# Adjacency masks on GpSimd, rows by transposes, diagonal blocks through ScalarE in a four-layer graph kernel

## The chip, the cores and the metric

The kernel runs on one core of a Trainium2 chip. The metric is the device time of one execution in microseconds (us). Four compute engines work side by side, each through its own instructions in order: TensorE (PE; PEld is its weight load), VectorE (DVE), ScalarE (ACT) and GpSimd (POOL). SyncE (SP) issues the DMAs. They meet through semaphores.

## The reference

For each of 16 graphs of 1024 nodes with 256 features and a dense adjacency `adj`, four layers follow, each with a residual and a layer norm:

```python
x = layernorm(x + L0(x, adj))   # graph convolution on 25 nodes
z = x @ W.T + bW                # layer 1: attention
e = ai + aj.T ; e = where(e >= 0, e, 0.2 * e)
att = softmax(concat([where(adj > 0, e, -9e15), -1e9]))[:, :n]
x = layernorm(x + att @ z)
x = layernorm(x + relu(((1 + eps) * x + adj @ x) @ W1 + b1) @ W2 + b2)        # layer 2
h = (eps * x + adj @ x) @ W1 + b1                                             # layer 3
x = layernorm(x + silu(rmsnorm(h)) @ W2 + b2)
```

Everything is 32-bit float. The large products are made of three matmuls each, from a high part (`_hi`) and a rest (`_lo`) of both operands.

## The kernel before

A prologue makes layer 0 of all graphs and prepares the weights. Then one loop runs over the graphs. Nodes lie in eight tiles (`t`, `k`) of 128 rows, and products are made in two halves (`h`) of 512 columns. Every engine has its own function `graph(b, ...)`, whose order is written out by hand; there is no planner. Graphs overlap: while graph `b` is in layers 1 to 3, its functions also finish layer 3 of graph `b - 1` and prepare the attention of graph `b + 1`.

What the change touches:

- **Attention scores.** SyncE loads the adjacency's rows of graph `b + 1` into `att` (`load_row`), four after the first half of layer 1 of graph `b`, four after the second. TensorE spreads the columns `aj` to all partitions (`aj_rows`, L732), VectorE copies them into `aj_row` and `aj_row2`. For each of the eight row tiles VectorE runs `score_mask` (L1333: `att` into `neg_mask`, which lies in `scratch`), then the leaky scores (L1345, from `aj_row2`, `shift` and `aj_row` into `att`), then adds the mask and takes each row's maximum (L1350), with a small `negated_top` (L1357) between. ScalarE takes the exponentials (L989). Later TensorE transposes `att` (`turn_att`, L705) through two banks, ScalarE takes the high part (L951), VectorE the rest (L1242).
- **Columns of the adjacency.** For layers 2 and 3 the plain adjacency is turned as well (`turn_col`, L719). For its diagonal blocks POOL has added `cI2` before. ScalarE takes the high part (`turn_col_hi`, L957), VectorE the rest (`turn_col_lo`, L1252). Layer 3 needs another diagonal: VectorE writes the block plus `gapI` into `diag3`, which lies in `hid` (L1251), ahead of its subtraction. `diag_hi` (L981, ScalarE) and `diag_lo` (L1166, POOL) later put these blocks into `mt_hi` and `mt_lo`.
- **The row of layer 3's norm.** `rms_row` (L846) spreads the factors `rms` over a bank as `aj_rows` does. VectorE's `scale_hidden` (L1394) reads it; ScalarE's `silu` and `tile_hi` and a subtraction into `hid_lo` (L1161 on POOL, L1382 on VectorE) follow, and `second_step3` (L819) multiplies.
- **Layer norm.** VectorE's `statistics` (L1294 to L1302) leaves the variance in `ve`, POOL takes the power -0.5 (`rstd_of`, L1131), VectorE normalizes (L1309), ScalarE takes `x_hi` (L985), POOL `x_lo` (L1136), and TensorE's next aggregation (L754 to L756) waits for `x_lo`. POOL also adds biases (`add_covered_bias`, L1147; `add_bias`, L1142).

Of the kernel before, what the change touches and what calls it, by code (L numbers as in the profile page):

```python
# [7 lines left out]
ALU = mybir.AluOpType  # L8
# [442 lines left out]
def layers(nc, sb, sem, banks, ident, ones, WT_hi, WT_lo, W12_hi, W12_lo, W13_hi, W13_lo,  # L451
# [26 lines left out]
    neg_mask = scratch  # L478
# [45 lines left out]
    s_diag = sem("diagonal_added")  # L524
    s_diag_hi, s_diag_lo = sem("layer3_diagonal_hi"), sem("layer3_diagonal_lo")
# [87 lines left out]
    with nc.Block() as block:  # L613
# [81 lines left out]
        def _(pe):  # L695
# [29 lines left out]
            def aj_rows(b, first):  # L725
                pe.wait_ge(s_aj, b + 1)
                for i in range(2):
                    if not first:
                        turn_free(i, turn_aj_use(b))
                    for j in HALF_TILES:  # L730
                        t = 4 * i + j
                        mm = nc.tensor.matmul(turn_bank[i][:, j * P:(j + 1) * P], aj[:, t:t + 1].to_broadcast([P, P]),  # L732
                                              ident[:], start=True, stop=True)
                    mm.then_inc(s_turned[i], 1)
# [103 lines left out]
            def rms_row(b, h):  # L838
                pe.wait_ge(s_rms, half_count(b, h))
                if h == 0:  # L840

                    pe.wait_ge(s_a_lo, DT * agg_count(b, 3, 1) - 1)
                else:
                    pe.wait_ge(s_scaled, hid3_count(b, 0, HT3 - 1))
                for j in HALF_TILES:
                    mm = nc.tensor.matmul(row_bank[:, j * P:(j + 1) * P],  # L846
                                          rms[:, h, j:j + 1].to_broadcast([P, P]), ident[:], start=True, stop=True)
                mm.then_inc(s_rms_row, 1)
# [98 lines left out]
        def _(act):  # L947
# [6 lines left out]
            def turn_col_hi(b, k, h):  # L954
                i = col_bank(k, h)
                act.wait_ge(s_turned[i], turn_col_use(b, k, h) + 1)
                nc.scalar.activation(mt_hi[:, k, half_cols(h)], turn_bank[i][:], ACT.Copy).then_inc(s_turn_hi[i], 1)  # L957
# [18 lines left out]
            def diag_hi(b, h):  # L976

                act.wait_ge(s_agg, DT * agg_count(b, 2, h))
                for k in (4 * h + 2, 4 * h + 3):
                    act.wait_ge(s_turn_free[col_bank(k, h)], turn_col_use(b, k, h) + 1)  # L980
                nc.scalar.activation(diag_blocks(mt_hi, h), diag3[:, 4 * h:4 * h + 4, :], ACT.Copy).then_inc(s_diag_hi, 1)  # L981
# [145 lines left out]
        def _(pool):  # L1127
# [15 lines left out]

            def add_covered_bias(b, t, buf):
# [28 lines left out]
            def graph(b, buf, first, last):  # L1173
# [50 lines left out]
            for h in range(2):  # L1224
                rstd_of(0, 0, h)
            for t in range(NT):
# [10 lines left out]
        def _(dve):  # L1237
# [7 lines left out]
            def turn_col_lo(b, k, h):  # L1245
                i, cols = col_bank(k, h), half_cols(h)
                dve.wait_ge(s_turn_hi[i], hi_col_use(b, k, h) + 1)
                if k // 4 == h:
                    if b > 0:
                        dve.wait_ge(s_diag_lo, half_count(b - 1, h))  # L1250
                    nc.vector.tensor_tensor(diag3[:, k, :], turn_bank[i][:, k % 4 * P:(k % 4 + 1) * P], gapI[:], ALU.add)  # L1251
# [77 lines left out]
            def score_mask(b, t):  # L1329
                dve.wait_ge(s_att_in[t], (b + 1) * 16)  # L1330
                if t > 0:
                    dve.wait_ge(s_masked, b * NT + t)
                nc.vector.tensor_scalar(neg_mask[:], att[:, t, :], 0.0, MASKED, ALU.is_le, ALU.mult).then_inc(s_mask, 1)  # L1333

            def scores(b, t, masked=False):

                if not masked:
                    score_mask(b, t)
                own = att[:, t, :]
# [4 lines left out]
                dve.wait_ge(s_mask, b * NT + t + 1)  # L1344
                nc.vector.scalar_tensor_tensor(out=own, in0=aj_row2[:], scalar=shift[:, t:t + 1],  # L1345
                                               in1=aj_row[:], op0=ALU.add, op1=ALU.max).then_inc(s_leaky, 1)
                dve.wait_ge(s_leaky, b * NT + t + 1)
                if t > 0 and t != 3:
                    negated_top(b, t - 1)
                nc.vector.tensor_tensor_reduce(out=own, in0=own, in1=neg_mask[:], scale=1.0, scalar=-3.0e38,  # L1350
                                               op0=ALU.add, op1=ALU.max, accum_out=top[:, t:t + 1]).then_inc(s_masked, 1)
                if t == NT - 1:
                    negated_top(b, t)
# [43 lines left out]
            def graph(b, buf, first, last):  # L1397
# [17 lines left out]
                turn_col_lo(b, 5, 0)  # L1415
                if not last:
                    normalize(b + 1, 0, 0, 1 - buf)
                if not first:
                    residual(b - 1, 3, 1, 1 - buf)
                turn_col_lo(b, 6, 0)  # L1420
                if not first:
                    statistics(b - 1, 3, 1, 1 - buf)
# [38 lines left out]
                if not last:  # L1461
                    score_mask(b + 1, 3)
# [6 lines left out]
                if not last:  # L1469
                    score_mask(b + 1, 5)  # L1470
# [89 lines left out]
```

## Time and profile before

| | us |
|---|---|
| median of 3 runs | 2960.78 (2960.55 to 2961.52) |
| the profiled execution's own time | 2959.64 |
| its span in the trace | 2957.8 |
| busy: PE, DVE, ACT, POOL | 2744.2, 2281.0, 1416.0, 1270.1 |

Times in the rows are microseconds from the span's start, "mean ns" is nanoseconds. A timeline row merges like instructions that follow each other: the duration is from the first start to the last end, and `[0.53 <-POOL rstd L1131]` says how long the engine was idle before and which instruction ended that. Ends of matmuls are modelled, so two rows of PE may overlap; the distance of starts is what counts there.

### The profile page before, as it was taken

Reading aid. Unit: us, or ns where it says so; the run is one execution under the profiler, and the core shown is the slowest. Engines: PE = TensorE matmul, PEld = TensorE weight load, DVE = VectorE, ACT = ScalarE, POOL = GpSimd, SP = SyncE. Lnnn points to the kernel's source line nnn. Section 1 sums busy time; section 2 is a strip of 40 time slices with the busy share of each in tenths; the row PEclk is TensorE's granted clock in tenths of the full one; section 3 lists DMA queues with packets and bytes.
Section 4 is the critical chain, followed back from the end, with each engine's and each line's share of the span. In section 5 each row is a group of like instructions: output and inputs, shape, how many; then the busy total and the mean of one; then the engine's idle time right before and its main releaser. Section 6 shows DMA issues by size and latency. Waiting matters only on the chain.

```text
span 2957.8 us, 42083 instructions
## 1 busy us (share of the span) xinstructions
PE 2744.2 (93%) x15050; PEld 2311.4 (78%) x15050; DVE 2281.0 (77%) x4837; ACT 1416.0 (48%) x2644; POOL 1270.1 (43%) x1360
## 2 busy tenths in 40 slices
PE   3819999999999999999999999999999999999997
PEld 3717787878878787888878787887878788887886
DVE  3266889797878879787887979788887978788734
ACT  0223553736464463646456373635546364644624
POOL 1103355444534444444544544453554435444432
PEclk8958999999999999999999999999999999999998
DMA  4024030220404021030403112040402203040200
GB/s 138 1 77 129 1 122 22 71 72 8 136 1 143 1 83 61 29 115 1 143 1 109 35 59 85 1 143 1 143 1 79 65 19 125 1 143 1 62 10 15
DMA packets 205504, 181.10 MB, mean 61 GB/s; under 512 B 17616, under 2 KB 186992, under 8 KB 205296
## 3 DMA queue, kind: packets, MB, share of 16 engines
q1 hardware_dynamic: 197728, 177.06, 18.6%
q10 hardware_dynamic: 7568, 1.34, 0.3%
q8 instruction: 121, 1.98, 0.3%
q14 instruction: 87, 0.71, 0.1%
HBM read 161.17 MB, written 17.19 MB: 60 GB/s over the span
## 4 chain that ended last, share of the span: by engine, by line
DVE 40%; PE 37%; POOL 7%; ACT 6%; issue 5%; DMA 0%; DVEq 0%; SPq 0%; ACTq 0%; POOLq 0%
PE bank L794 12%; PE bank L819 7%; DVE att L1345 4%; PE bank L754 4%; DVE stat L1294 4%; DVE sq_sum L1317 4%; PE bank L756 4%; DVE x_even L1309 4%; PE bank L755 4%; DVE att L1350 4%; DVE x_odd L1309 4%; PE bank L705 3%; POOL rstd L1131 3%; DVE mt_lo L1252 2%; DVE scratch L1333 2%
## 5 line engine op out<-in xcount | busy, mean ns | idle before, releaser
L754 PE MATMUL bank<-mt_hi,x_hi 128*128 128x512 f32 x1536 | 637.3, 415 | 7.8 <-POOL x_lo L1136 6.2
L756 PE MATMUL bank<-mt_hi,x_lo 128*128 128x512 f32 x1536 | 603.4, 393 | 0.0
L755 PE MATMUL bank<-mt_lo,x_hi 128*128 128x512 f32 x1536 | 600.9, 391 | 0.0
L1131 POOL TENSOR_TENSOR rstd<-ve,neg_half 128x4 f32<-128x4 f32 x128 | 144.9, 1132 | 568.9 <-DVE ve L1302 568.9
L754 PEld LDWEIGHTS bank<-mt_hi,x_hi 128*128 128x128 f32 x1536 | 289.7, 189 | 90.4 <-POOL x_lo L1136 20.9
L756 PEld LDWEIGHTS bank<-mt_hi,x_lo 128*128 128x128 f32 x1536 | 289.0, 188 | 64.7
L1378 DVE TENSOR_TENSOR sq_sum<-sq_sum,scratch 128x512 f32<-128x512 f32 x224 | 154.7, 691 | 231.8 <-ACT scratch L1020 231.7
L755 PEld LDWEIGHTS bank<-mt_lo,x_hi 128*128 128x128 f32 x1536 | 290.5, 189 | 48.5
L794 PE MATMUL bank<-a_hi,W_hi 128*128 128x512 f32 x768 | 318.1, 414 | 7.2 <-DVE a_lo L1266 7.2
L819 PE MATMUL bank<-W_hi,hid_hi 128*128 128x256 f32 x1024 | 295.0, 288 | 20.7 <-DVE hid_lo L1382 15.9
L794 PE MATMUL bank<-a_hi,W_lo 128*128 128x512 f32 x768 | 303.9, 396 | 0.0
L794 PE MATMUL bank<-a_lo,W_hi 128*128 128x512 f32 x768 | 303.3, 395 | 0.0
L989 ACT ACTIVATE att<-att,neg_top 128x1024 f32<-128x1024 f32 x128 | 147.3, 1151 | 319.6 <-DVE neg_top L1357 319.2
L957 ACT ACTIVATE mt_hi<-bank 128x512 fp32r<-128x512 f32 x256 | 152.0, 594 | 297.4 <-PE bank L719 295.7
L819 PE MATMUL bank<-W_hi,hid_lo 128*128 128x256 f32 x1024 | 287.1, 280 | 0.0
L819 PE MATMUL bank<-W_lo,hid_hi 128*128 128x256 f32 x1024 | 286.7, 280 | 0.0
L1136 POOL TENSOR_TENSOR x_lo<-x_even,x_hi 128x256 fp32r<-128x256 f32 x192 | 181.6, 960 | 210.3 <-ACT x_hi L985 210.3
L1136 POOL TENSOR_TENSOR x_lo<-x_odd,x_hi 128x256 fp32r<-128x256 f32 x192 | 178.1, 942 | 165.2 <-ACT x_hi L985 165.2
L1011 ACT ACTIVATE hid<-bank,b 128x512 f32<-128x512 f32 x256 | 176.4, 689 | 148.6 <-PE bank L819 103.3
L1025 ACT ACTIVATE hid<-hid 128x512 f32<-128x512 f32 x256 | 160.9, 629 | 144.3 <-DVE hid L1394 142.6
L805 PE MATMUL bank<-W,hid 128*128 128x256 f32 x1024 | 226.2, 379 | 0.0
L819 PEld LDWEIGHTS bank<-W_hi,hid_hi 128*128 128x128 f32 x1024 | 193.8, 189 | 33.1 <-issue 27.5
(149 smaller groups left out, 6231.8 us busy)
## 6 DMA issues: line engine op xcount, KB each, us to landing
att<-in_adj SPq DMA_DIRECT2D x128, 512.0 KB, 7.5
adj_col<-in_adj SPq DMA_DIRECT2D x256, 256.0 KB, 2.9
out<-x_even SPq DMA_DIRECT2D x64, 128.0 KB, 2.7
out<-x_odd SPq DMA_DIRECT2D x64, 128.0 KB, 2.7
x_even<-in_x SPq DMA_DIRECT2D x56, 128.0 KB, 4.7
x_odd<-in_x SPq DMA_DIRECT2D x56, 128.0 KB, 3.7
G<-in_L_gnn_W SPq DMA_DIRECT2D x2, 2560.0 KB, 13.8
W_f<-in_L_gnn_W SPq DMA_DIRECT2D x1, 1024.0 KB, 9.0
```

What stands on the lines that cost most here:

```text
L754: nc.tensor.matmul(dst[:], hi, mt_hi[:, k, cols], start=k == 0, stop=False)
L755: nc.tensor.matmul(dst[:], hi, mt_lo[:, k, cols], start=False, stop=False)
L756: mm = nc.tensor.matmul(dst[:], lo, mt_hi[:, k, cols], start=False, stop=done)
L794: mm = nc.tensor.matmul(hid_bank[i % 2][:], l[:, d, cols], r[:, d, :], start=(d == 0 and n == 0), stop=(d == DT - 1 and n == 2))
L805: mm = nc.tensor.matmul(out_bank[t // 2][:, t % 2 * D:(t % 2 + 1) * D], src[:, t * P:(t + 1) * P], W22[:, m, :], start=(m == 0 and t % 2 = ...
L819: mm = nc.tensor.matmul(out_bank[t // 2][:, t % 2 * D:(t % 2 + 1) * D], l[:, cols], r[:, m, :], start=(m == 0 and t % 2 == 0 and n == 0), ...
L1011: nc.scalar.activation(hid[:, m, :], src, ACT.Identity, bias=b13[:, m:m + 1])
L1025: nc.scalar.activation(h_m, h_m, ACT.Silu).then_inc(s_silu, 1)
L1131: nc.gpsimd.tensor_tensor(rstd[:, norm, own], ve[:, norm, own], neg_half[:, 0:4], ALU.pow)\
L1136: nc.gpsimd.tensor_tensor(x_lo[:, t, :], x_bufs[buf][:, t, :], x_hi[:, t, :].bitcast(F32), ALU.subtract).then_inc(s_x_lo, 1)
L1309: nc.vector.tensor_scalar(own, own, mv[:, t, 0:1], rstd[:, layer, t:t + 1], ALU.subtract, ALU.mult).then_inc(s_y[layer], 1)
L1378: nc.vector.tensor_tensor(sq_sum[:], sq_sum[:], sq[:, m % 2, :], ALU.add).then_inc(s_sq_sum, 1)
```

## The change

- `score_mask` moves from VectorE to POOL and works in place: `att` becomes 0 or -9e15. VectorE keeps two steps a row: the leaky scores go to `raw` (the old `neg_mask` place), and the second step adds `raw` to `att` with the maximum. Where VectorE had taken a mask ahead of `normalize`, for rows 3 and 5, it takes the leaky step.
- `aj_rows` and `rms_row` use transposes instead of matmuls with the identity.
- ScalarE copies the diagonal blocks into `diag3`, and POOL adds `gapI` to four of them at once (`diag_gap`).
- Two orders change: POOL's `rstd_of(b + 1, 0, 0)` stands after four of the eight covered biases, and VectorE's `normalize(b + 1, 0, 0)` behind the residual and the statistics of `b - 1`.

```diff
-                        mm = nc.tensor.matmul(turn_bank[i][:, j * P:(j + 1) * P], aj[:, t:t + 1].to_broadcast([P, P]),
-                                              ident[:], start=True, stop=True)
+                        mm = nc.tensor.transpose(turn_bank[i][:, j * P:(j + 1) * P],
+                                                 aj[:, t:t + 1].to_broadcast([P, P]), ident[:])
...
-                    mm = nc.tensor.matmul(row_bank[:, j * P:(j + 1) * P],
-                                          rms[:, h, j:j + 1].to_broadcast([P, P]), ident[:], start=True, stop=True)
+                    mm = nc.tensor.transpose(row_bank[:, j * P:(j + 1) * P],
+                                             rms[:, h, j:j + 1].to_broadcast([P, P]), ident[:])
...
             def turn_col_hi(b, k, h):
                 act.wait_ge(s_turned[i], turn_col_use(b, k, h) + 1)
+                if k // 4 == h:
+                    if b > 0 and k % 4 == 0:
+                        act.wait_ge(s_diag_lo, half_count(b - 1, h))
+                    nc.scalar.activation(diag3[:, k, :], turn_bank[i][:, k % 4 * P:(k % 4 + 1) * P], ACT.Copy)\
+                      .then_inc(s_diag_kept, 1)
...
             def diag_hi(b, h):
-                for k in (4 * h + 2, 4 * h + 3):
-                    act.wait_ge(s_turn_free[col_bank(k, h)], turn_col_use(b, k, h) + 1)
+                act.wait_ge(s_diag3, half_count(b, h))
...
+            def score_mask(b, t):                     # POOL
+                pool.wait_ge(s_att_in[t], (b + 1) * 16)
+                own = att[:, t, :]
+                nc.gpsimd.tensor_scalar(own, own, 0.0, MASKED, ALU.is_le, ALU.mult).then_inc(s_mask, 1)
...
+            def diag_gap(b, h):                       # POOL
+                pool.wait_ge(s_diag_kept, b * NT + 4 * h + 4)
+                own = diag3[:, 4 * h:4 * h + 4, :]
+                gap = gapI[:].rearrange("p (a n) -> p a n", a=1).to_broadcast([P, 4, P])
+                nc.gpsimd.tensor_tensor(own, own, gap, ALU.add).then_inc(s_diag3, 1)
...
                 for t in range(NT):                   # POOL, graph
                     add_covered_bias(b, t, buf)
-                if not last:
-                    rstd_of(b + 1, 0, 0)
+                    if t == 3 and not last:
+                        rstd_of(b + 1, 0, 0)
                 if not first:
                     rstd_of(b - 1, 3, 1)
+                if not last:
+                    for t in range(2):
+                        score_mask(b + 1, t)
                 rstd_of(b, 1, 0)
                 for t in tiles(0):
                     x_low(b, 1, t, buf)
                 for k in range(4, NT):
                     diagonal(b, k)
+                if not last:
+                    score_mask(b + 1, 2)
+                diag_gap(b, 0)
                 rstd_of(b, 1, 1)
                 if not last:
                     rstd_of(b + 1, 0, 1)
                 for t in tiles(1):
                     x_low(b, 1, t, buf)
+                diag_gap(b, 1)
                 for t in range(NT):
                     add_bias(b, 1, t, buf)
-                for h in range(2):
-                    diag_lo(b, h)
+                diag_lo(b, 0)
+                if not last:
+                    for t in range(3, 5):
+                        score_mask(b + 1, t)
+                diag_lo(b, 1)
+                if not last:
+                    for t in range(5, NT):
+                        score_mask(b + 1, t)
                 rstd_of(b, 2, 0)
...
+            for t in range(NT):                       # POOL, ahead of the loop
+                score_mask(0, t)
...
-                    nc.vector.tensor_tensor(diag3[:, k, :], turn_bank[i][:, k % 4 * P:(k % 4 + 1) * P], gapI[:], ALU.add)
...
-            def score_mask(b, t):                     # VectorE
-                nc.vector.tensor_scalar(neg_mask[:], att[:, t, :], 0.0, MASKED, ALU.is_le, ALU.mult).then_inc(s_mask, 1)
...
+            def scores(b, t, leaky=False):
+                if not leaky:
+                    score_leaky(b, t)
+                if t > 0 and t != 3:
+                    negated_top(b, t - 1)
+                own = att[:, t, :]
+                dve.wait_ge(s_mask, b * NT + t + 1)
+                dve.wait_ge(s_leaky, b * NT + t + 1)
+                nc.vector.tensor_tensor_reduce(out=own, in0=own, in1=raw[:], scale=1.0, scalar=-3.0e38,
+                                               op0=ALU.add, op1=ALU.max, accum_out=top[:, t:t + 1]).then_inc(s_masked, 1)
...
+            def score_leaky(b, t):
+                    dve.wait_ge(s_masked, b * NT + t)
+                nc.vector.scalar_tensor_tensor(out=raw[:], in0=aj_row2[:], scalar=shift[:, t:t + 1],
+                                               in1=aj_row[:], op0=ALU.add, op1=ALU.max).then_inc(s_leaky, 1)
...
                 turn_col_lo(b, 5, 0)                  # VectorE, graph
-                if not last:
-                    normalize(b + 1, 0, 0, 1 - buf)
                 if not first:
                     residual(b - 1, 3, 1, 1 - buf)
+                    statistics(b - 1, 3, 1, 1 - buf)
                 turn_col_lo(b, 6, 0)
-                if not first:
-                    statistics(b - 1, 3, 1, 1 - buf)
+                if not last:
+                    normalize(b + 1, 0, 0, 1 - buf)
                 turn_col_lo(b, 7, 0)
...
-                    score_mask(b + 1, 3)
+                    score_leaky(b + 1, 3)
                 normalize(b, 2, 0, buf)
...
-                    score_mask(b + 1, 5)
+                    score_leaky(b + 1, 5)
                 normalize(b, 2, 1, buf)
```

## Rows read from the trace of the kernel before

**Rows 1.** The page, part 1: busy us, share of the span, instructions.

```profile
PE 2744.2 (93%) x15050; PEld 2311.4 (78%) x15050; DVE 2281.0 (77%) x4837; ACT 1416.0 (48%) x2644; POOL 1270.1 (43%) x1360
```

**Rows 2.** Waits of PE in one graph, 1413 to 1582.7: us, times, longest.

```profile
PE bank L732 <- DVE aj L1323: 1.4, 1, 1.4
PE bank L819 <- DVE hid_lo L1382: 1.0, 1, 1.0
...
PE bank L794 <- DVE a_lo L1266: 0.5, 1, 0.5
PE bank L754 <- POOL x_lo L1136: 0.4, 2, 0.2
```

**Rows 3.** Timeline of PE over that graph: start, us, line, operation.

```profile
1410.70 1.04 PE L705 MATMUL bank<-ident,att 128*128 128x128 f32 x8
1411.49 0.48 PE L754 MATMUL bank<-mt_hi,x_hi 128*128 128x512 f32 x1
...
1418.13 1.05 PE L846 MATMUL bank<-ident,rms 128*128 128x128 f32 x8
1418.94 0.48 PE L754 MATMUL bank<-mt_hi,x_hi 128*128 128x512 f32 x1
...
1484.69 2.05 PE L732 MATMUL bank<-ident,aj 128*128 128x128 f32 x16 [1.44 <-DVE aj L1323]
1486.50 0.48 PE L754 MATMUL bank<-mt_hi,x_hi 128*128 128x512 f32 x1
...
1580.22 1.04 PE L705 MATMUL bank<-ident,att 128*128 128x128 f32 x8
```

**Rows 4.** Timeline of DVE over that graph.

```profile
1421.87 4.92 DVE L1309 TENSOR_SCALAR x_even<-x_even,mv,rstd 128x256 f32<-128x256 f32 x4
...
1431.81 0.28 DVE L1251 TENSOR_TENSOR hid<-bank,gapI 128x128 f32<-128x128 f32 x1
1432.00 0.68 DVE L1252 TENSOR_TENSOR mt_lo<-bank,mt_hi 128x512 fp32r<-128x512 f32 x1
...
1442.55 1.38 DVE L1309 TENSOR_SCALAR x_even<-x_even,mv,rstd 128x256 f32<-128x256 f32 x4 [1.97 <-POOL rstd L1131]
...
1492.03 1.59 DVE L1333 TENSOR_SCALAR scratch<-att 128x1024 f32<-128x1024 f32 x1
...
1507.23 1.28 DVE L1345 SCALAR_TENSOR_TENSOR att<-aj_row,shift 128x1024 f32<-128x1024 f32 x1
...
1511.35 1.63 DVE L1345 SCALAR_TENSOR_TENSOR att<-aj_row,shift 128x1024 f32<-128x1024 f32 x1
```

**Rows 5.** Groups by form, whole span: busy us, mean ns, idle before, releaser.

```profile
L1251 DVE TENSOR_TENSOR hid<-bank,gapI 128x128 f32<-128x128 f32 x128 | 36.7, 287 | 35.8 <-ACT mt_hi L957 35.8
L213 ACT ACTIVATE H<-bank,g_b 128x96 f32<-128x96 f32 x4 | 1.3, 337 | 0.0
L242 POOL MEMSET H<- 128x4096 f32 x1 | 3.5, 3511 | 0.0
```

**Rows 6.** Timeline of POOL over that graph.

```profile
1421.44 5.19 POOL L1161 TENSOR_TENSOR hid_lo<-hid,hid_hi 128x512 fp32r<-128x512 f32 x4 [0.63 <-ACT hid_hi L1030]
...
1447.74 1.01 POOL L1131 TENSOR_TENSOR rstd<-ve,neg_half 128x4 f32<-128x4 f32 x1 [5.22 <-DVE ve L1302]
...
1504.50 1.40 POOL L1131 TENSOR_TENSOR rstd<-ve,neg_half 128x4 f32<-128x4 f32 x1 [11.43 <-DVE ve L1302]
...
1556.24 0.61 POOL L1157 CAST hid_hi<-hid 128x512 fp32r<-128x512 f32 x1 [4.24 <-ACT hid L1025]
```

**Rows 7.** Timeline of SP's DMA queue over that graph: the first four rows' loads.

```profile
1429.90 3.47 SPq L626 DMA_DIRECT2D att<-in_adj  x4
```

**Rows 8.** The page, part 6: DMA issues, count, KB each, us to landing.

```profile
att<-in_adj SPq DMA_DIRECT2D x128, 512.0 KB, 7.5
```

**Rows 9.** Timeline of DVE ahead of the loop, graph 0's scores.

```profile
181.50 0.68 DVE L1333 TENSOR_SCALAR scratch<-att 128x1024 f32<-128x1024 f32 x1
...
184.99 0.69 DVE L1333 TENSOR_SCALAR scratch<-att 128x1024 f32<-128x1024 f32 x1
```

More of the change, by code:

```diff
@@ L477, in layers @@
     bias_tmp = scratch[:].rearrange("p (i n) -> p i n", i=4)
-    neg_mask = scratch
+    raw = scratch
     sq_sum = sb("sq_sum", [P, HALF])
@@ L524, in layers @@
     s_diag = sem("diagonal_added")
+    s_diag_kept, s_diag3 = sem("diagonal_kept"), sem("layer3_diagonal")
     s_diag_hi, s_diag_lo = sem("layer3_diagonal_hi"), sem("layer3_diagonal_lo")
@@ L1247, in turn_col_lo @@
                 dve.wait_ge(s_turn_hi[i], hi_col_use(b, k, h) + 1)
-                if k // 4 == h:
-                    if b > 0:
-                        dve.wait_ge(s_diag_lo, half_count(b - 1, h))
-                    nc.vector.tensor_tensor(diag3[:, k, :], turn_bank[i][:, k % 4 * P:(k % 4 + 1) * P], gapI[:], ALU.add)
                 nc.vector.tensor_tensor(mt_lo[:, k, cols], turn_bank[i][:], mt_hi[:, k, cols].bitcast(F32),
@@ L1327, in attention_columns @@
                 nc.vector.tensor_scalar(floor[:], ai[:], -1.0, SINK, ALU.mult, ALU.add).then_inc(s_shift, 1)
-            def score_mask(b, t):
-                dve.wait_ge(s_att_in[t], (b + 1) * 16)
-                if t > 0:
-                    dve.wait_ge(s_masked, b * NT + t)
-                nc.vector.tensor_scalar(neg_mask[:], att[:, t, :], 0.0, MASKED, ALU.is_le, ALU.mult).then_inc(s_mask, 1)
-            def scores(b, t, masked=False):
-                if not masked:
-                    score_mask(b, t)
-                own = att[:, t, :]
+            def scores(b, t, leaky=False):
[3 more added lines that the diff above has]
+                    negated_top(b, t - 1)
+                own = att[:, t, :]
+                dve.wait_ge(s_mask, b * NT + t + 1)
+                dve.wait_ge(s_leaky, b * NT + t + 1)
+                nc.vector.tensor_tensor_reduce(out=own, in0=own, in1=raw[:], scale=1.0, scalar=-3.0e38,
+                                               op0=ALU.add, op1=ALU.max, accum_out=top[:, t:t + 1]).then_inc(s_masked, 1)
+                if t == NT - 1:
+                    negated_top(b, t)
+            def score_leaky(b, t):
                 if t == 0:
@@ L1343, in scores @@
                         dve.wait_ge(s_turn_free[i], turn_aj_use(b) + 1)
-                dve.wait_ge(s_mask, b * NT + t + 1)
-                nc.vector.scalar_tensor_tensor(out=own, in0=aj_row2[:], scalar=shift[:, t:t + 1],
+                else:
+                    dve.wait_ge(s_masked, b * NT + t)
+                nc.vector.scalar_tensor_tensor(out=raw[:], in0=aj_row2[:], scalar=shift[:, t:t + 1],
                                                in1=aj_row[:], op0=ALU.add, op1=ALU.max).then_inc(s_leaky, 1)
[L1347 to L1353, printed above, removed]
             def negated_top(b, t):
@@ L1415, in graph @@
                 turn_col_lo(b, 5, 0)
+                if not first:
+                    residual(b - 1, 3, 1, 1 - buf)
+                    statistics(b - 1, 3, 1, 1 - buf)
+                turn_col_lo(b, 6, 0)
                 if not last:
                     normalize(b + 1, 0, 0, 1 - buf)
-                if not first:
-                    residual(b - 1, 3, 1, 1 - buf)
-                turn_col_lo(b, 6, 0)
-                if not first:
-                    statistics(b - 1, 3, 1, 1 - buf)
                 turn_col_lo(b, 7, 0)
```

## The prediction

> **What bounds the kernel now.** I read the page first, then the waits of TensorE over one graph of the steady state, then the four engines' timelines over that graph, and last the chain of waits at the start. The page's line 1 says that TensorE (PE) is busy for 93% of the span and VectorE (DVE) for 77%, with GpSimd (POOL) at 43% and ScalarE (ACT) at 48% [rows 1]. An average over stages does not say which of the first two sets the time, so I took one graph. The transposes of the last attention tile end a graph; two such groups start at 1410.70 and 1580.22 us, so a graph takes 169.52 us [rows 3]. In it TensorE waits six times and 4.6 us in all; the largest wait, 1.44 us, is for VectorE's attention column `aj`, the next, 0.98 us, for `hid_lo` of the first layer-3 tile, then 0.5 us for `a_lo` [rows 2, 3]. So TensorE's own work is about 165 us of 169.5, and VectorE is what it waits for when it waits. A change can gain in two ways: by shortening TensorE's work, or by bringing VectorE earlier at those waits, and the second cannot give more than the waits hold. SyncE and the DMA queues end no wait of TensorE in the steady state.
>
> **Rows by transposes.** A row made by matmuls is recorded as two instructions per 128-column block (eight for the four blocks of `rms_row`, sixteen for the eight of `aj_rows`); a transpose of the same shape is recorded as one. `rms_row` runs from 1418.13 to 1418.94, 0.81 us, and `aj_rows` from 1484.69 to 1486.50, 1.81 us, while eight transposes run from 1410.70 to 1411.49, 0.79 us [rows 3]. So `aj_rows` should fall by 1.81 - 0.79 = 1.02 us and each `rms_row` by 0.81 - 0.40 = 0.41 us. Whether a transpose whose stationary operand is one column repeated costs the same is not shown; the bounds are nothing gained and these values, and I take the values, since the matmul already loads the same repeated column. Per graph there are two `rms_row`. The one of the first half stands ahead of the 0.98 us wait for `hid_lo`, and that wait follows the aggregation's last step through ACT, DVE, ACT and DVE, not the row alone: what the row gives, the wait takes, so I count 0. The other one counts 0.41 us, because VectorE's `scale_hidden` starts from it.
>
> **VectorE up to `aj`.** From that `rms_row` to `aj` VectorE works almost without a pause, so `aj` comes earlier by what its stream loses.
> - The order of `normalize(b+1, 0, 0)` changes. VectorE idles 1.97 us there for POOL's reciprocal root, because POOL makes it after all eight biases [rows 4]. Moved ahead of the last four biases and with the residual in front, the wait should go: -1.97 us. The biases behind it come about 1 us later; their first reader is a residual some 20 us on.
> - The diagonal add leaves VectorE. The add and the subtraction after it start 0.19 us apart [rows 4], so four blocks of the second half give 0.8 us. In the first half VectorE waits for ACT before these adds (35.8 us over 64 waits [rows 5]), and ACT now gets a copy ahead of each and is later there. The price of a 128x128 copy from PSUM is not shown; it lies between the add's 0.19 us and the 0.34 us of a 96-column ACT instruction [rows 5] or a bit above. I take 0.3 us: 4 x 0.3 less one 0.2 = +1.0 us. The four copies of the second half meet ACT idle.
> - POOL does more beside VectorE: two adds of the gap (`diag_gap`, two inputs, 128x512) and masks 0 to 2. The add is priced by `hid_lo`, 5.19 us for four, 1.3 us each. A mask of 128x1024 with one input is not shown. From below: the 128x512 cast took 0.61 us and a memset 3.51 us for 4096 columns, 0.86 ns a column, so 0.61 + 512 x 0.86 ns = 1.05 us. From above: two such two-input instructions, 2.6 us [rows 5, 6]. I take 1.3 us, near the cast, the nearest row with one input. So 2 x 1.3 + 3 x 1.3 = 6.5 us of POOL lies beside VectorE. What that costs VectorE is bounded by 0 and 6.5 us. The score step took 1.28 us alone and 1.63 us beside POOL [rows 4], about 0.3 more; half of VectorE's instructions here read one SBUF tensor or none. I take 6.5 x 0.5 x 0.3 = +1.0 us.
>
> Sum up to `aj`: -0.41 - 1.97 - 0.8 + 1.0 + 1.0 = -1.2 us, out of a wait of 1.44 us and smaller ones ahead of it. With `aj_rows` -1.02 us, TensorE is 2.2 us earlier behind it.
>
> **The score rows.** Three masks leave VectorE ahead of `agg_lo(b, 2, 1)`: one took 1.59 us beside POOL [rows 4], alone it takes 0.68 us [rows 9], so with the third about 3 us. The masks now on POOL are five here, 6.5 us, nearly all beside two-input steps: +2 us at 0.3. Net -1 us, enough to remove the 0.5 us wait for `a_lo`: -0.45 us. Later, in rows 3 and 5, the wait for the reciprocal root covers the leaky step instead of the mask; TensorE does not wait there now, so I count 0.
>
> **POOL's queue and the loads.** Behind masks 0 and 1 stands `rstd_of(b, 1, 0)`, for which `normalize` and with it `x_hi`, `x_lo` and layer 2 wait. POOL idled 5.22 us ahead of the reciprocal root at 1447.74 and 11.43 us ahead of that at 1504.50 [rows 6]. The two masks fit below about 2.6 us each. Masks 3 to 7 share the second gap with one before it; with `diag_gap` and the add of the diagonal in between, they fit below about 3.3 us each. The rows they read are issued from 1429.90 us for 3.47 us and take 7.5 us to land [rows 7, 8], so masks 0 and 1 at about 1445 us find them in place. Should they be late, the same reciprocal root would be late. Nothing of SyncE's queue moves.
>
> **Start.** The eight score rows of graph 0 are in the chain at 3.4 us a row (181.50 to 184.99 [rows 9]), of which the mask and its hand-over are 0.7 us: about 6 us, less about 2 us for masks beside the column sums: -4 us.
>
> **Sum.** -1.2 - 1.02 - 0.45 = -2.65 us for each of 15 graphs (the last has no next scores) is -40 us, with the start -44 us. The profiled execution took 2959.64 us, its span 2957.8; it stands 1.1 us below the median of the runs. 2959.64 - 44 = 2915.6; I say **2916 us**.
>
> **A rule that speaks against it.** The 0.3 above is from the row: 1.63 us for 1.28. On the other hand four normalizations beside POOL's `hid_lo` took 4.92 us [rows 4], as long as POOL's four, so there each waited for one. The Trainium skill, SBUF — State Buffer, section "Who interferes with whom", has a VectorE instruction with two SBUF inputs contend with a GpSimd instruction that reads SBUF, and calls the shared port an exclusive lock. By that, the score step beside POOL would be as late as POOL is long; its row shows sharing, the normalizations' row shows the lock.
>
> **Rivals.**
> 1. Every TensorE wait ahead of the scores goes, with no contention: the 3.2 us of waits up to `aj` with the 0.41, then 1.02 and 0.45: -5.1 us a graph, 2959.6 - 76 - 6 = **2878 us**. For it: VectorE loses 7 us of masks in a graph. Against: POOL gets about 13 us.
> 2. VectorE gains nothing, POOL takes it back; the transposes alone remain: 1.43 x 15 = 21 us, **2938 us**.
> 3. Nothing: the two cancel, within 0.2% of 2960.8 (about what this kernel's measurement can tell from no change, 6 us).
> 4. Slower: the lock holds for the score steps too. Five masks then stop VectorE for 6.5 us where it loses 3, so `agg_lo(b, 2, 1)` is 3.5 us late, and the 6.5 us up to `aj` cost 3.2 instead of 1.0, so TensorE gains 1.02 there and loses 1.0. 3 us a graph: **3005 us**. It decides once POOL's extra work costs VectorE more than 0.6 of its own length. A mask of over 3 us leads the same way: at 4 us the first reciprocal root is 2 us late and the second 3, with 5 x 15 = 75 us, **3035 us**. For it: the 4.92 us row. Against: 1.63.
>
> **Chances.** Forecast (2895 to 2932) 0.50; rival 2 (2932 to 2955) 0.17; rival 1 (below 2895) 0.13; rival 3 0.05; rival 4 0.15. Faster by over 0.2% is the first three, 0.80; within 0.05; slower 0.15. The range from 2872 to 2962 leaves out about 0.05 below and 0.15 above.
>
> **What would show it.** The `aj` row: eight instructions in 0.8 us, the wait ahead of it below 1 us. `rms_row` of the first half shorter and the wait for `hid_lo` longer by as much. VectorE's wait before `normalize(b+1, 0, 0)` gone. The mask on POOL between 1.05 and 2.6 us, the score step near 1.6 us beside it; no wait of VectorE for the mask. What would make it wrong: masks over 3 us, VectorE waiting for `mask` or for `rstd`, or a score step stretched by a whole mask.

## The result and the profile after

The changed kernel takes 2947.47 us (median of 6 runs, 2942.62 to 2948.39) beside 2960.41 us for the kernel before on the same chip: a ratio of 0.9954, 95% interval 0.9941 to 0.9967. It gains 13 us where 44 were forecast, and lies in the range. The profiled execution took 2946.86 us. From one `aj_rows` to the next a graph takes 168.74 us on average (14 distances of starts in TensorE's timeline) where it took 169.59: -0.855 us a graph, 12 us over 14 graphs. In this trace the start gives nothing (the second `aj_rows` comes 0.8 us later), and the tail 1.6 us.

The page's busy line, where [rows 1] stood before:

```profile
PE 2729.7 (93%) x14794; PEld 2291.2 (78%) x14794; DVE 2231.0 (76%) x4581; ACT 1440.8 (49%) x2772; POOL 1782.3 (61%) x1520
```

GpSimd is busy for 512 us more, and one row of the page's groups is 497 us of that, the mask:

```profile
L1153 POOL TENSOR_SCALAR att<-att 128x1024 f32<-128x1024 f32 x128 | 497.4, 3886 | 10.4
```

3.89 us each. I had taken 1.3, with an upper bound of 2.6. VectorE lost 128 masks, each 0.68 us alone, and yet is busy for only 50 us less: what stays there became longer. The waits of TensorE in one graph (1405.86 to 1574.57), against [rows 2]:

```profile
PE bank L733 <- DVE aj L1351: 2.1, 1, 2.1
PE bank L820 <- DVE hid_lo L1408: 1.2, 1, 1.2
PE bank L720 <- DVE mt_lo L1280: 0.7, 2, 0.5
PE bank L755 <- POOL x_lo L1141: 0.2, 1, 0.2
```

The wait for `aj`, which should have nearly gone, grew from 1.4 to 2.1 us. TensorE's timeline there, against [rows 3], and the same place in stretches (after the stretch and its length: busy us of PE, PEld, DVE, ACT and POOL, the granted clock, DMA share, GB/s):

```profile
1479.46 1.09 PE L733 MATMUL bank<-ident,aj 128*128 128x128 f32 x8 [2.07 <-DVE aj L1351]
1480.30 0.52 PE L755 MATMUL bank<-mt_hi,x_hi 128*128 128x512 f32 x1
```

```profile
1475.00:1478.00 3.00, 2.39 (x11) 1.66 (x9) 2.90 (x7) 0.00 (x0) 3.00 (x5) 1.00 0.01 3
1478.00:1481.40 3.40, 1.94 (x11) 1.78 (x12) 3.33 (x8) 0.00 (x0) 3.32 (x2) 0.88 0.00 0
1481.40:1484.00 2.60, 2.60 (x7) 1.97 (x6) 2.60 (x5) 0.00 (x0) 2.52 (x2) 0.50 0.00 0
```

The row itself is as short as forecast: 1479.46 to 1480.30 is 0.84 us for eight instructions, 1.81 before. Behind the wait the granted clock falls to 0.50, the 1.2 GHz level, in six of these 14 graphs; in the kernel before it does so in none.

VectorE and GpSimd in the same graph, against [rows 4] and [rows 6]:

```profile
1439.28 2.10 DVE L1337 TENSOR_SCALAR x_even<-x_even,mv,rstd 128x256 f32<-128x256 f32 x4
...
1441.90 2.09 DVE L1337 TENSOR_SCALAR x_even<-x_even,mv,rstd 128x256 f32<-128x256 f32 x4
...
1478.30 1.10 DVE L1351 TENSOR_SCALAR aj<-qj,c_cols 128x8 f32<-128x8 f32 x1
...
1487.01 2.24 DVE L1378 SCALAR_TENSOR_TENSOR scratch<-aj_row,shift 128x1024 f32<-128x1024 f32 x1
...
1502.27 1.82 DVE L1337 TENSOR_SCALAR x_odd<-x_odd,mv,rstd 128x256 f32<-128x256 f32 x4 [2.30 <-POOL rstd L1136]
```

```profile
1440.13 7.42 POOL L1153 TENSOR_SCALAR att<-att 128x1024 f32<-128x1024 f32 x2
1447.69 1.03 POOL L1136 TENSOR_TENSOR rstd<-ve,neg_half 128x4 f32<-128x4 f32 x1
...
1470.97 7.00 POOL L1147 TENSOR_TENSOR x_odd<-x_odd,b_row 128x256 f32<-128x256 f32 x8
1477.94 1.44 POOL L1183 TENSOR_TENSOR mt_lo<-hid,mt_hi 128x512 fp32r<-128x512 f32 x1
1479.46 7.34 POOL L1153 TENSOR_SCALAR att<-att 128x1024 f32<-128x1024 f32 x2
...
1488.26 12.87 POOL L1153 TENSOR_SCALAR att<-att 128x1024 f32<-128x1024 f32 x3
1501.21 1.03 POOL L1136 TENSOR_TENSOR rstd<-ve,neg_half 128x4 f32<-128x4 f32 x1
```

VectorE's 1.97 us wait ahead of `normalize(b+1, 0, 0)` is gone (the row at 1441.90 has no idle time before it), as forecast. But beside masks 0 and 1 the two normalizations take 2.1 us for 1.38; a score step takes 2.24 for 1.28; and the 8-column step that makes `aj` takes 1.10 us behind `diag_lo`, where 0.23 would do. GpSimd's idle time ahead of layer 1's first reciprocal root, `rstd_of(b, 1, 0)`, is used up. It was 5.12 us in the kernel before, at 1453.86; the 5.22 us that the prediction took stand ahead of the root for layer 3 of graph `b - 1`. Layer 1's root is still in time for VectorE, which waits 0.56 us for it (0.53 in e6, where the order changes and the masks stay): the new order leaves GpSimd 6.21 us there in e6, and VectorE, with two longer normalizations, asks for it later. The first root of layer 2 comes late: VectorE waits 2.30 us for it, where it waited 0.91. TensorE's waits for `x_lo`, behind both, are 4.7 us over the steady state, where they were 6.2.

### The profile page after: what moved, and what is told of

Its sections match the earlier page's. It is cut to its first block, busy times and chain, and to the rows that moved or that the text cites. A ratio compares the mean times of both kernels' runs of the same rounds, so it can differ in the third digit from the quotient of the medians.

```text
span 2945.1 us, 41417 instructions
## 1 busy us (share of the span) xinstructions
PE 2729.7 (93%) x14794; PEld 2291.2 (78%) x14794; DVE 2231.0 (76%) x4581; ACT 1440.8 (49%) x2772; POOL 1782.3 (61%) x1520
## 3 DMA queue, kind: packets, MB, share of 16 engines
q10 hardware_dynamic: 7568, 1.34, 0.3%
## 4 chain that ended last, share of the span: by engine, by line
PE 44%; DVE 26%; POOL 12%; ACT 6%; issue 5%; DMA 1%; SPq 0%; DVEq 0%; ACTq 0%; POOLq 0%
PE bank L795 15%; PE bank L820 7%; POOL att L1153 5%; PE bank L755 5%; DVE stat L1322 5%; PE bank L757 4%; PE bank L756 4%; PE bank L806 4%; PE bank L706 3%; DVE x_odd L1337 3%; DVE x_even L1337 3%; DVE sq_sum L1345 3%; DVE mt_lo L1280 2%; DVE hid L1420 2%; POOL rstd L1136 2%
## 5 line engine op out<-in xcount | busy, mean ns | idle before, releaser
L1153 POOL TENSOR_SCALAR att<-att 128x1024 f32<-128x1024 f32 x128 | 497.4, 3886 | 10.4
L820 PE MATMUL bank<-W_hi,hid_hi 128*128 128x256 f32 x1024 | 294.9, 288 | 25.3 <-DVE hid_lo L1408 19.1
L1141 POOL TENSOR_TENSOR x_lo<-x_even,x_hi 128x256 fp32r<-128x256 f32 x192 | 191.6, 1012 | 154.1 <-ACT x_hi L990 154.1
L1141 POOL TENSOR_TENSOR x_lo<-x_odd,x_hi 128x256 fp32r<-128x256 f32 x192 | 187.0, 988 | 148.4 <-ACT x_hi L990 148.4
L1136 POOL TENSOR_TENSOR rstd<-ve,neg_half 128x4 f32<-128x4 f32 x128 | 151.2, 1182 | 189.4 <-DVE ve L1330 186.3
L1188 POOL TENSOR_TENSOR rms<-ms,neg_half 128x4 f32<-128x4 f32 x32 | 32.4, 1012 | 341.4 <-DVE ms L1413 341.4
```

The lines of the kernel that those rows point to most:

```text
L820: mm = nc.tensor.matmul(out_bank[t // 2][:, t % 2 * D:(t % 2 + 1) * D], l[:, cols], r[:, m, :], start=(m == 0 and t % 2 == 0 and n == 0), ...
L1136: nc.gpsimd.tensor_tensor(rstd[:, norm, own], ve[:, norm, own], neg_half[:, 0:4], ALU.pow)\
L1141: nc.gpsimd.tensor_tensor(x_lo[:, t, :], x_bufs[buf][:, t, :], x_hi[:, t, :].bitcast(F32), ALU.subtract).then_inc(s_x_lo, 1)
L1153: nc.gpsimd.tensor_scalar(own, own, 0.0, MASKED, ALU.is_le, ALU.mult).then_inc(s_mask, 1)
```

## The experiments

Twelve experiments ran. Ten are in the table; e10 and e14 time single instructions. "A graph" is the mean distance from one `aj_rows` to the next. The ratio is to the kernel before on the same chip, whose median lay between 2958.53 and 2960.41 us on the chips used here.

| kernel | us | ratio, 95% | a graph, us |
|---|---|---|---|
| before | 2960.41 | 1 | 169.59 |
| changed | 2947.47 | 0.9954 (0.9941, 0.9967) | 168.74 |
| e1 transposes alone | 2954.21 | 0.9978 (0.9969, 0.9988) | 169.17 |
| e6 transposes and order | 2919.04 | 0.9856 (0.9843, 0.987) | 166.83 |
| e2 all but the masks | 2931.44 | 0.9906 (0.9893, 0.992) | 167.70 |
| e4 masks alone | 3001.34 | 1.0143 (1.0129, 1.0157) | 172.63 |
| e3 all, `aj_rows` by matmuls | 2947.01 | 0.9957 (0.9944, 0.9969) | 168.84 |
| e8 e2, masks on ScalarE | 2898.87 | 0.979 (0.9777, 0.9803) | 165.88 |
| e9 e8, late biases | 2851.52 | 0.9626 (0.9613, 0.964) | 162.57 |
| e13 e9 without the diagonal part | 2844.20 | 0.9607 (0.9594, 0.962) | 162.28 |
| e12 before, late biases | 2954.37 | 0.9982 (0.9973, 0.9991) | 169.23 |
| e11 changed, short step for the mask | 2972.49 | 1.0043 (1.003, 1.0055) | 170.38 |

**e1.** The kernel before with the change's two edits of `aj_rows` and `rms_row` alone.

> The kernel before with the two transposes alone. My prediction's step: the attention rows 1.02 us and one rms row 0.41 us shorter in each of 15 graphs, so 21 us less, about 2939 us, ratio 0.993. Theory of the clock: the pause for the attention column and the transposes behind it bring stretches of half clock, which take back most of the 1.02 us: ratio 0.995 to 0.998, and the trace shows such stretches just behind the attention rows. Rival, VectorE alone sets the time: ratio above 0.998.

TensorE's waits, 300 to 2930 us (in all, times, longest), as everywhere below:

```profile
PE bank L794 <- DVE a_lo L1266: 23.4, 16, 1.5
PE bank L732 <- DVE aj L1323: 20.2, 14, 1.5
PE bank L819 <- DVE hid_lo L1382: 19.1, 16, 1.2
```

A graph is 0.43 us shorter, the second `rms_row`. Of `aj_rows`' 0.97 us nothing is left at the second group of hidden tiles (layer 2's products with `W1`, L794, for its second half): the waits for `a_lo` are 1.46 us each (23.4 / 16; 7.2 in all before, in the same stretch), so VectorE sets that point, not TensorE. The granted clock never falls behind the row here, so the theory of the clock does not hold for e1.

**e2.** The changed kernel with the masks on VectorE again, as before.

> The changed kernel with the masks back on VectorE, everything else kept. Theory of the port: the masks of 3.7 us on POOL hold VectorE's normalizations and sums ahead of the attention column, so without them the column comes 2 us or more earlier in each graph and the kernel is faster than the changed one: 2915 to 2935 us, ratio to the kernel before 0.985 to 0.992. Rival: taking the masks off VectorE is what gives the gain, so this one falls back behind the changed kernel, ratio 0.997 to 1.000.

TensorE's waits in e2, then in the changed kernel:

```profile
PE bank L733 <- DVE aj L1332: 28.7, 14, 2.1
...
PE bank L795 <- DVE a_lo L1275: 12.9, 9, 1.5
...
PE bank L720 <- DVE mt_lo L1261: 1.1, 6, 0.3
```

```profile
PE bank L733 <- DVE aj L1351: 28.7, 14, 2.1
...
PE bank L720 <- DVE mt_lo L1280: 9.8, 29, 0.6
...
PE bank L795 <- DVE a_lo L1294: 5.5, 9, 0.9
PE bank L755 <- POOL x_lo L1141: 4.7, 22, 0.2
```

Without the masks the change is 16 us faster than with them, as expected, but the wait for `aj` is the same. The masks on GpSimd cost TensorE waits for `mt_lo` and `x_lo` and save it some of those for `a_lo`. By the starts of TensorE's instructions the changed kernel gains 0.38 us on e2 in the first 49 us behind `aj_rows`, the stretch of the score rows, and loses 1.42 us from there to the next wait for `aj`. The loss begins at 137 us, when masks 0 and 1 have just run, and ends behind mask 2.

**e3.** The changed kernel with one edit taken back:

```diff
-    mm = nc.tensor.transpose(turn_bank[i][:, j * P:(j + 1) * P], aj[:, t:t + 1].to_broadcast([P, P]), ident[:])
+    mm = nc.tensor.matmul(turn_bank[i][:, j * P:(j + 1) * P], aj[:, t:t + 1].to_broadcast([P, P]), ident[:], start=True, stop=True)
```

> The changed kernel with the attention rows as matmuls again, the rms rows still transposes. Theory of the clock: no stretch of half clock in the steady state and the time of the changed kernel within 0.15%, ratio 0.995 to 0.997. If the transposes of the attention rows keep their 1 us: 15 us more, ratio 1.000 to 1.001.

The same time as the changed kernel. The clock falls behind the wait for `aj` in six of 14 graphs, with matmuls in that place; in e1, with transposes and a wait of 1.45 us, in none. So it isn't the transposes. It came where that wait was 2.0 us, though not in every graph, and twice in e12, there behind a wait of 1.8 us for `a_lo`; what decides it is left open.

**e4.** The kernel before with the masks on GpSimd alone.

> The kernel before with the masks on POOL alone. Theory of the port: VectorE loses ahead of the attention column what POOL's masks hold it, about 2 us a graph, and gains nothing that TensorE waits for but 0.5 us: slower than before by 10 to 30 us, ratio 1.003 to 1.010. Rival, the masks bring the gain: ratio 0.994 to 0.997.

```profile
PE bank L732 <- DVE aj L1342: 32.3, 15, 2.2
PE bank L754 <- POOL x_lo L1136: 29.0, 28, 1.8
PE bank L719 <- DVE mt_lo L1271: 27.3, 44, 1.2
```

42 us slower by the ratio, where 10 to 30 were expected. Here masks 0 and 1 make the first reciprocal root late and with it `x_lo` (29.0 us, 6.2 before): the second mechanism of my fourth rival, at nearly the mask length it named. In the changed kernel the new order starts the masks earlier, and the root is in time (1447.69). The granted clock adds a little: it falls in eight of 14 graphs here, and those are 1.04 us longer than the others (173.07 beside 172.03).

**e6.** e1 and the two changed orders, nothing else.

> The kernel before with both kinds of rows by transposes and the two changed orders; no masks on GpSimd, no diagonal blocks by ScalarE. If the gain of the version without masks (2931, a graph 1.89 us shorter, of which the transposes alone had 0.43) comes from the order, as the prediction's step of -1.97 us has it, this one is as fast, 2928 to 2935, and VectorE's wait ahead of normalize(b+1, 0, 0) is gone here too. If the diagonal adds leaving VectorE carry it, this one lies halfway, 2942 to 2950.

2919, faster than expected: the order alone is worth 169.17 - 166.83 = 2.34 us a graph. The wait for `aj` is as long as in e1 (20.0 us in 14 waits); what went are smaller waits ahead of it, for `x` (8.9 us in e1), for `x_lo` (5.8) and half of that for `mt_lo` (4.3 of 9.5). The same subtraction says that the diagonal part, added in e2, costs 167.70 - 166.83 = 0.87 us.

**e10, e14.** Single instructions behind the end of the changed kernel, and pairs of streams side by side.

```diff
+            nc.gpsimd.tensor_scalar(flat[:, 0, :], flat[:, 0, :], 0.0, MASKED, ALU.is_le, ALU.mult)
...
+            for t in range(4):   # GpSimd, while VectorE does eight adds or sixteen one-input steps
+                nc.gpsimd.tensor_scalar(att[:, t, :], att[:, t, :], 0.0, MASKED, ALU.is_le, ALU.mult).then_inc(s_gp, 1)
```

> The changed kernel with single instructions timed behind its end, when the other engines are still: on GpSimd the mask of 128x1024 in place, the same into another place, with the comparison alone, one multiplication, multiply and add, a copy, a two-input add, and a mask of 512 columns; then VectorE's two-input add and one-input step alone; then four masks beside VectorE's two-input adds, four masks beside its one-input steps, and four GpSimd adds beside its adds. If the mask's 3.7 us is its own price, it takes 3.5 to 3.8 us alone; if VectorE's reads stretched it, 1.05 to 2.6 us alone and 3.7 only beside the adds. By the prediction's sharing, an add of VectorE grows by 0.3 of its length beside the mask; by the lock it is as late as a mask is long.

> Behind the end of the changed kernel again: four of GpSimd's short steps (1 * a - 1, 1.04 us alone) beside eight two-input adds of VectorE, four beside its one-input steps, and four of GpSimd's two-input adds beside eight one-input steps. The kernel with that short step in the mask's place was slower (2972) than with the mask of 3.6 us (2947). If the short step holds VectorE for all of its length, VectorE loses 1.0 us or more for each, as much as beside a mask three times as long (0.87 us beside adds, 1.5 beside one-input steps, worked out from the earlier run); if it shares as the mask does, VectorE loses 0.2 to 0.35 us for each and the slowness must come from somewhere else.

GpSimd alone (L1272 the mask in place, L1273 into another place, L1274 the comparison, L1275 one multiplication, L1276 multiply and add, L1277 a copy, L1278 a two-input add):

```profile
L1272 POOL TENSOR_SCALAR adj_col<-adj_col 128x1024 f32<-128x1024 f32 x1 | 3.6, 3632 | 0.1
L1273 POOL TENSOR_SCALAR adj_col<-adj_col 128x1024 f32<-128x1024 f32 x1 | 3.6, 3627 | 0.1
L1275 POOL TENSOR_SCALAR adj_col<-adj_col 128x1024 f32<-128x1024 f32 x1 | 2.8, 2777 | 0.0
L1274 POOL TENSOR_SCALAR adj_col<-adj_col 128x1024 f32<-128x1024 f32 x1 | 2.8, 2774 | 0.1
L1278 POOL TENSOR_TENSOR att<-att 128x1024 f32<-128x1024 f32 x1 | 2.3, 2337 | 0.0
...
L1276 POOL TENSOR_SCALAR adj_col<-adj_col 128x1024 f32<-128x1024 f32 x1 | 1.0, 1045 | 0.0
L1277 POOL COPY adj_col<-adj_col 128x1024 f32<-128x1024 f32 x1 | 1.0, 1036 | 0.0
```

VectorE, alone (L1591 two inputs, L1593 one) and beside GpSimd's masks (L1597, L1602) and its adds (L1607), then in e14 beside the short step (1 * a - 1; L1597, L1602) and eight one-input steps beside GpSimd's adds (L1607), with the first of those adds:

```profile
2970.25 4.63 DVE L1591 TENSOR_TENSOR hid<-adj_col 128x1024 f32<-128x1024 f32 x4 [26.22 <-POOL att L1279]
2974.80 2.49 DVE L1593 TENSOR_SCALAR hid<-adj_col 128x1024 f32<-128x1024 f32 x4
...
2977.40 11.68 DVE L1597 TENSOR_TENSOR hid<-adj_col 128x1024 f32<-128x1024 f32 x8
...
2994.42 15.55 DVE L1602 TENSOR_SCALAR hid<-adj_col 128x1024 f32<-128x1024 f32 x16
...
3010.98 17.74 DVE L1607 TENSOR_TENSOR hid<-adj_col 128x1024 f32<-128x1024 f32 x8
```

```profile
2975.69 12.52 DVE L1597 TENSOR_TENSOR hid<-adj_col 128x1024 f32<-128x1024 f32 x8
...
2988.21 13.07 DVE L1602 TENSOR_SCALAR hid<-adj_col 128x1024 f32<-128x1024 f32 x16
...
3001.28 4.89 DVE L1607 TENSOR_SCALAR hid<-adj_col 128x1024 f32<-128x1024 f32 x8
```

```profile
3001.45 6.92 POOL L1288 TENSOR_TENSOR adj_col<-att 128x1024 f32<-128x1024 f32 x1 [7.33 <-DVE mv L1605]
```

The mask's price is its own: 3.63 us with nothing beside it. What it takes from VectorE: eight adds alone are 8 x 4.63 / 4 = 9.26 us, beside the masks 11.68. Four masks took 16.73 us there, so 2.8 of them ran in that time: 2.42 / 2.8 = 0.87 us a mask. Sixteen one-input steps alone are 16 x 2.49 / 4 = 9.96, beside masks (four in 16.26 us, so 3.8 of them) 15.55: 1.46 us a mask. The short step, 1.04 us alone, takes (12.52 - 9.26) / 4 = 0.82 and (13.07 - 9.96) / 4 = 0.78 us. A two-input add of GpSimd (2.34 us) takes (17.74 - 9.26) / 4 = 2.1 us from VectorE's adds, nearly its whole length. Beside the eight one-input steps it is the other way round: they lose nothing (4.89 us, alone 4.98), and GpSimd's first add takes 6.92 us and ends 2.2 us behind the last of them; its other three, with VectorE done, take 2.33 each.

Single instructions show that VectorE is held for a time and not slowed evenly. Beside the masks one of its adds takes 1.21 or 2.05 us, a one-input step 0.68 or 1.5: a hold of 0.84 us, three of them in the 2.8 masks beside the adds, seven in the 3.8 beside the one-input steps. Each short step brings one such hold, and each of GpSimd's adds one of 2.14 us (an add of 3.36). That is neither of the two outcomes expected, 0.3 of an add's length or a whole mask.

**e11.** The changed kernel, in the mask's place:

```diff
-                nc.gpsimd.tensor_scalar(own, own, 0.0, MASKED, ALU.is_le, ALU.mult).then_inc(s_mask, 1)
+                nc.gpsimd.tensor_scalar(own, own, 1.0, -1.0, ALU.mult, ALU.add).then_inc(s_mask, 1)
```

> The changed kernel with another step in the mask's place on GpSimd: 1 * att - 1 of the same 128x1024 tile in place, which took 1.04 us alone where the mask took 3.63. It leaves out the mask itself (the values are not 0 and -9e15, so the result is not the reference's); every wait and place stays. If the size of the mask is what the prediction had wrong, the time falls below the version with the masks on VectorE (2931), to 2900 to 2922, about where the prediction lay, and VectorE's wait of 2.3 us for rstd(b, 2, 0) is gone. If any eight passes of GpSimd over SBUF beside VectorE cost as much, it stays at 2935 to 2950.

This refuted my first account, that the mask's length was all that I had wrong. GpSimd's step fell to 1.42 us in place, and the kernel became 25 us slower. VectorE ahead of and behind `aj`:

```profile
1318.74 1.10 DVE L1351 TENSOR_SCALAR aj<-qj,c_cols 128x8 f32<-128x8 f32 x1
1319.76 1.09 DVE L1352 TENSOR_SCALAR ai<-qi,c_cols 128x8 f32<-128x8 f32 x1
1320.89 0.98 DVE L1354 TENSOR_SCALAR shift<-ai 128x8 f32<-128x8 f32 x1
...
1321.85 1.28 DVE L1294 TENSOR_TENSOR a_lo<-bank,a_hi 128x512 fp32r<-128x512 f32 x2
```

Three steps of 0.2 us take 1 us each, beside `diag_lo` and two of the short steps, and `a_lo` stands behind them: TensorE waits 27.6 us in all for `a_lo` (5.5 in the changed kernel) and 22.3 for `mt_lo` (9.8). By e14 each short step still takes 0.8 us, more than the mask's own 0.68 on VectorE.

**e8.** e2 with the masks on ScalarE:

```diff
+            def score_mask(b, t):                     # ScalarE: four after agg_hi(b, 1, 1), four after diag_hi(b, 0)
+                act.wait_ge(s_att_in[t], (b + 1) * 16)
+                nc.scalar.activation(att[:, t, :], att[:, t, :], ACT.Relu, bias=mask_bias[:], scale=-1.0e36).then_inc(s_mask, 1)
...
-                nc.vector.tensor_tensor_reduce(out=own, in0=own, in1=raw[:], scale=1.0, scalar=-3.0e38, op0=ALU.add,
+                nc.vector.tensor_tensor_reduce(out=own, in0=raw[:], in1=own, scale=1.0, scalar=-3.0e38, op0=ALU.subtract,
```

> The version without masks on GpSimd (2931), with the masks moved to ScalarE instead: one activation a row, max(0, 9e15 - 1e36 att), in place, four after the second a_hi of layer 1, four after the first diag_hi, where ScalarE idles 4.9 and 8.9 us; VectorE's second step subtracts it. If the masks' removal from VectorE is worth what was predicted (0.45 us a graph at the a_lo wait, and some of the start) and only GpSimd's price and place spoilt it, then 2912 to 2922 and a mask takes about 1.15 us as an exponential does. If the masks on VectorE cost nothing once GpSimd is free, 2928 to 2934; if ScalarE's late work becomes a wait, over 2934.

```profile
L996 ACT ACTIVATE att<-att,mask_bias 128x1024 f32<-128x1024 f32 x128 | 137.1, 1146 | 19.8 <-DMA att<-in_adj 19.0
```

33 us faster than e2, more than expected: 1.15 us a mask in ScalarE's idle time, and a graph is 1.82 us shorter. The clock falls behind the wait for `aj` in nine of 14 graphs, and here this costs time, as no wait for VectorE follows that would cover it: those graphs take 166.49 us, the others 164.76. The wait for `a_lo` falls from 12.9 to 0.9 us in all; the gain of `aj_rows` that e1 lost is kept.

**e9.** e8 with GpSimd's eight `add_bias(b, 1, t)` behind both `diag_lo`:

```diff
-                for t in range(NT):
-                    add_bias(b, 1, t, buf)
                 for h in range(2):
                     diag_lo(b, h)
+                for t in range(NT):
+                    add_bias(b, 1, t, buf)
```

> The kernel with the masks on ScalarE, and GpSimd's eight add_bias(b, 1, t) moved behind both diag_lo. Contention theory: the biases run beside VectorE's normalize(b+1, 0, 1) (3.2 us for 1.4) and the attention sums (0.84 us for 0.42), so about 4 us leave the path to aj, its wait of 2 us goes, and the time falls by 25 to 32 us against the kernel with the masks on ScalarE. Rival: TensorE's wait moves to the next link (a_lo of layer 2 or the residual that reads the biases) and the gain is under 10 us.

A sum of e2 beside the biases, and one of e9 without them:

```profile
1294.19 0.84 DVE L1326 SCALAR_TENSOR_TENSOR sq_sum<-x_odd,v_rows 128x256 f32<-128x256 f32 x1
```

```profile
1261.13 0.42 DVE L1343 SCALAR_TENSOR_TENSOR sq_sum<-x_odd,v_rows 128x256 f32<-128x256 f32 x1
```

47 us, more than the 25 to 32 expected; the wait for `aj` is gone, and with it every fall of the clock in the steady state. At 1.73 us for each of nine graphs the clock makes about 16 of the 47 us; the other 31 are as expected. Of TensorE's waits one of a size comes back in every graph, `hid_lo` at 1.2 us.

**e12.** The same move in the kernel before.

> The kernel before with nothing changed but GpSimd's eight add_bias(b, 1, t) moved behind both diag_lo. The wait for aj was taken in the prediction as VectorE's own work; if it is the biases that hold the attention sums (0.84 us each, GpSimd's own pace, for 0.42 alone), VectorE comes about 4 us earlier, the waits for aj (1.45 us a graph) and a_lo (0.45) go, and the time falls by 25 to 32 us, to 2928 to 2935. If the sums are as long as that for another reason, or the biases meet the score steps as badly, it stays within 8 us of 2960.

```profile
PE bank L794 <- DVE a_lo L1266: 27.3, 16, 1.8
```

The wait for `aj` is gone here too, but with the masks on VectorE behind it `a_lo` takes it over (7.2 before): 6 us, where 25 to 32 were expected.

**e13.** e9 without the diagonal part.

> The fastest version so far (masks on ScalarE, late biases, 2851.5) with the diagonal blocks given back to VectorE. By the difference of the two versions with and without that part (0.87 us a graph) the time would fall to 2836 to 2842. If that difference came through the wait for aj, which is gone here, it makes 2847 to 2856, as TensorE waits for hid_lo alone.

2844.20 us, the fastest, 116 us below the kernel before. The diagonal part costs 0.28 us a graph here, between the two expectations. In e2 it cost 0.87, and 0.62 of that is the wait for `aj`: 2.05 us in e2, 1.43 in e6, gone here. In e2 GpSimd's `diag_gap` (1.34 us) stands ahead of the biases, so that `diag_lo` behind them runs beside `aj`: that step takes 1.10 us there and 0.23 in e6.

## Why the prediction missed

Its terms for a graph beside what the kernels measured, each as the difference to the kernel without that part:

| term, us a graph | forecast | measured |
|---|---|---|
| `rms_row` of the second half | -0.41 | -0.43 (e1 - before) |
| order, the wait for the root | -1.97 | -2.34 (e6 - e1) |
| diagonal part: -0.8 + 1.0, and two `diag_gap` at 0.15 of 2.6 us | +0.6 | +0.87 (e2 - e6) |
| masks 0 to 2 ahead of `aj`: three at 0.15 of 1.3 us | +0.6 | +1.42 (changed - e2, up to the next `aj`) |
| score rows, `a_lo` | -0.45 | -0.38 (changed - e2, up to 49 us behind `aj_rows`) |
| `aj_rows` | -1.02 | 0 (gone in e1 and e2; 0.10 by e3) |
| sum | -2.65 | -0.86 |

- **What held.** The size of the order's gain, the second `rms_row`, the first one that gives nothing (the wait for `hid_lo` grows from 15.9 to 19.1 us over the steady state), the gain of the score rows, and that the diagonal part costs more than it gives. The first three terms alone would have made about 28 us. Two of these held in size more than in reason: the order's gain did not shorten the wait for `aj`, as e6 shows, and most of the diagonal part's cost came through that wait (e13) and is not shown to be that of ScalarE's copies.
- **First step that failed: "a mask of 128x1024 with one input ... I take 1.3 us, near the cast".** It is 3.63 us alone and 3.89 in the kernel, above my upper bound. One input was the wrong likeness: by e10 a copy and a multiply-add of that tile do take 1.04 us, a comparison or a lone multiplication 2.8.
- **The step behind it, 0.3 of half of GpSimd's time, failed too,** and e11 shows that it matters more. It made +0.6 us of masks 0 to 2, where 1.42 was measured: two normalizations of 2.1 us for 1.38, and a sum of 1.13 for 0.42 beside mask 2. By e10 VectorE pays 0.87 to 1.46 us for each mask on GpSimd and saves 0.68. A short step costs 0.8. In both forms tried, GpSimd took more than it gave. On ScalarE it did not: in e9 VectorE's sums beside four of those masks took 0.42 us each, all but one. My reason for the half was that instructions with one SBUF input or none go free. They don't: 0.62 became 0.97 us (15.55 / 16) beside the mask. My own rows had it already: the mask on VectorE, with one input, took 1.59 us beside POOL and 0.68 alone [rows 4, 9]. The Trainium skill, SBUF — State Buffer, section "Who interferes with whom", says of `tensor_scalar` with one source that its two-port modes contend as well; these rows agree. It also says that the loser of the shared pair blocks fully. GpSimd's two-input adds agree with that (2.1 of 2.34 us), the mask does not (0.84 at a time, of 3.63).
- **Second step: "with `aj_rows` -1.02 us, TensorE is 2.2 us earlier behind it".** The row is 0.97 us shorter, but VectorE's three score rows end the next wait, `a_lo`, and 0.45 us was not all that stood there: it was what the longer row had left uncovered. The term was worth its size only if the masks left VectorE for free. In e8 they do, and the graph gains 1.82 us. In the changed kernel the row's gain shows at first (TensorE is 0.81 us earlier behind it, mean of the 14 graphs) and is 0.35 us after 49 us. The slower clock is not what took it: graphs with its fall take 168.70 us and those without 168.77, and with the row made by matmuls again (e3) a graph is only 0.10 us longer.
- **The start: -4 forecast, +0.8 in the profiled execution.** The first `aj` is 5.3 us late there, but 1.1 us in e3, which has the same masks at the start, and 3.6 in e6, which has none on GpSimd. So what the masks do to the start is left open.
- **Rivals.** The second ("VectorE gains nothing, the transposes alone remain", 2938) came nearest in time but not in cause: the transposes alone give 6 us. The fourth was right that masks of this length cost more than they give (16 us in the changed kernel, 42 in e4), but the whole change is not slower. Of the two late reciprocal roots behind its 75 us the first is in time in the changed kernel, and the second, late for VectorE, is no wait of TensorE of any size.
- **A reading missed in the profile of before.** I wrote that VectorE works almost without a pause up to `aj`, and took that as its own work. By e12 half of the sums' time there was GpSimd's: 0.84 us for 0.42. A busy engine can be a waiting one.

## What to carry over

Before work goes to GpSimd, price it twice: its own duration for that very operation, and what it takes from VectorE beside it; if the second is more than VectorE saves, ScalarE's idle time can be the better place, as it was here. An instruction that takes twice its usual time in a timeline is a wait without a row: look for what GpSimd does in those microseconds, and move that first. A gain on one engine counts only up to the next wait that another engine ends, so list that wait and its owner before adding the term.

## What was not expected of the hardware

- On GpSimd, one tile of 128x1024: copy 1.04 us, multiply and add 1.04, multiplication alone 2.78, comparison alone 2.77, comparison and multiplication 3.63, two-input add 2.34.
- GpSimd's mask (3.63 us) and its short step (1.04 us) hold VectorE for the same 0.84 us at a time, the mask once or twice, the short step once.
- GpSimd's two-input adds stop VectorE's two-input adds for 2.1 us each. Eight one-input steps of VectorE in a row (0.61 us each) ran unslowed and held GpSimd's add until they were done: 6.92 us for 2.33.
- VectorE's 8-column steps, 0.2 us, take 1 us when a GpSimd instruction holds them.
- ScalarE's mask in place took 1.15 us, as much as its exponential of the same tile, though VectorE and GpSimd worked beside it.
